# NF4 decode with six two-sided curves in place of seven factors, and a new order of the context projections around the feed-forward

**Trace summary.** How to read it: one execution, slowest core, us unless ns; L and a number is a source line. 1 busy time by engine, 2 the same in 40 slices (tenths; PEclk the granted TensorE clock), 3 DMA queues, 4 the chain that set the end, 5 groups by cost and what they waited for, 6 DMA issues and landing times.

```text
span 1053.1 us, 14607 instructions
## 1 busy us (share of the span) xinstructions
PE 924.0 (88%) x4247; PEld 449.0 (43%) x4248; DVE 831.1 (79%) x1497; ACT 644.4 (61%) x910; POOL 216.8 (21%) x146
## 2 busy tenths in 40 slices
PE   1269998998897997899999999999999886899998
PEld 1134443443343454445454544545454433344443
DVE  6999999999986455587878788787878866777676
ACT  5458777777863556776667676767766842433331
POOL 0000000000000002544444444444444630000000
PEclk9679999999998998999999999999999998999999
DMA  7622423223210102977677766677568880223211
GB/s 261 219 60 60 120 60 105 74 73 106 60 33 7 61 1 31 192 130 157 138 153 155 148 126 157 130 163 145 120 114 160 189 221 8 91 91 114 95 30 40
DMA packets 221586, 115.83 MB, mean 110 GB/s; under 512 B 203632, under 2 KB 203632, under 8 KB 221552
## 3 DMA queue, kind: packets, MB, share of 16 engines
q1 hardware_dynamic: 221552, 115.41, 45.9%
HBM read 64.01 MB, written 1.05 MB: 62 GB/s over the span
## 4 chain that ended last, share of the span: by engine, by line
issue 62%; POOL 18%; PE 15%; DVE 3%; ACT 1%; DMA 0%; POOLq 0%; SPq 0%; DVEq 0%; ACTq 0%
POOL arena L406 18%; PE psum L662 15%; ACT arena L412 1%; DMA arena<-wo 0%; DVE arena L1368 0%; POOLq L405 0%; DVE arena L1289 0%; DVE bn L1020 0%; DVE arena L1374 0%; SPq L344 0%; DVE arena L1294 0%; DVE arena L1412 0%; DVE arena L1032 0%; DVE arena L1378 0%; ACT arena L644 0%
## 5 line engine op out<-in xcount | busy, mean ns | idle before, releaser
L662 PE MATMUL psum<-arena 128*128 128x512 f16 x2640 | 606.5, 383 | 65.8 <-DVE arena L1112 19.4
L662 PEld LDWEIGHTS psum<-arena 128*128 128x128 f16 (+1 forms) x2640 | 255.0, 98 | 388.9 <-issue 87.4
L406 POOL TENSOR_TENSOR arena<-arena 128x768 f16<-128x768 f32 x128 | 215.3, 1682 | 640.7 <-ACT arena L412 640.7
L412 ACT ACTIVATE arena<-arena 128x768 f16<-128x768 f32 (+2 forms) x212 | 193.0, 925 | 91.9 <-DVE arena L1374 68.8
L609 ACT ACTIVATE arena<-psum,neg_max,rq_now 128x768 f32<-128x768 f32 x128 | 126.7, 990 | 116.7 <-DVE neg_max L1271 114.2
L438 ACT ACTIVATE arena<-arena,factor_b 128x1536 f32<-128x1536 int32 x98 | 153.9, 1572 | 71.2 <-DVE arena L1054 69.4
L1054 DVE SCALAR_TENSOR_TENSOR arena<-arena 128x768 f32<-128x768 f32 x196 | 175.8, 952 | 1.7 <-ACT arena L438 1.2
L1262 DVE TENSOR_REDUCE row_max<-psum 128x1 f32<-128x768 f32 x128 | 122.1, 954 | 67.5 <-PE psum L865 67.3
L864 PE MATMUL psum<-arena 128*128 (+1 forms) x384 | 133.4, 383 | 2.7 <-ACT arena L609 2.6
L710 PE MATMUL psum<-arena 128*128 128x512 f32 x224 | 102.0, 609 | 11.6 <-DVE arena L1172 8.2
L412 ACT ACTIVATE arena<-psum 128x512 f32 (+3 forms) x126 | 71.5, 584 | 66.1 <-PE psum L662 45.3
(11 more groups left out here) (118 smaller groups left out, 600.5 us busy)
## 6 DMA issues: line engine op xcount, KB each, us to landing
arena<-experts SPq DMA_DIRECT2D x20, 768.0 KB, 4.4
arena<-codes SPq DMA_DIRECT2D x14, 768.0 KB, 5.0
arena<-absmax SPq DMA_DIRECT2D x28, 384.0 KB, 6.9
arena<-wq SPq DMA_DIRECT2D x8, 1024.0 KB, 6.1
arena<-wo SPq DMA_DIRECT2D x16, 512.0 KB, 4.7
arena<-ctx SPq DMA_DIRECT2D x2, 1024.0 KB, 11.6
arena<-ctx_t SPq DMA_DIRECT2D x1, 2048.0 KB, 17.5
arena<-wv SPq DMA_DIRECT2D x1, 2048.0 KB, 21.9
```

Source lines behind the costliest of these rows:

```text
L406: pool.tensor_tensor(lo, probs[n % 2], hi, ALU.subtract).then_inc(probs_split, 1)
L412: nc.scalar.activation(o, i, ACT.Copy, scale=scale).then_inc(done, 1)
L662: m = nc.tensor.matmul(o, lhs(a, k), rhs(b, k), start=first and n == 0, stop=last and n == total - 1)
```

**Starting point.**

| what | value |
|---|---|
| time, median of 3 runs | 1060.32 us (1055.94 to 1064.32) |
| the profiled execution's own time | 1055.5 us |
| its span | 1053.1 us |
| mean granted clock of TensorE | 0.969 |
| busy over the span: TensorE, VectorE, ScalarE, GpSimd | 924.0, 831.1, 644.4, 216.8 us |
| busy in 211 to 260 us (49 us of the feed-forward): TensorE, VectorE, ScalarE | 43.32, 46.95, 37.22 us |
| busy in 260 to 310 us (50 us of it) | 45.58, 47.44, 38.97 us |

**Reference program.**

```python
x = x + _L0_xattn_ref(_layernorm(x), ctx_4096, ...)     # q1 = fake_quant(x1); q2 = fake_quant(x2); q1 @ q2
x = x + _L0_ffn_ref(_layernorm(x), ...)
x = x + _L1_xattn_ref(_layernorm(x), ctx_4096, ...)
x = x + _L1_ffn_ref(_layernorm(x), ...)

def dequant_nf4(q, absmax, shape):
    w = NF4_CODE[q.reshape(-1)]                         # 16 levels, -1 ... 0 ... 1
    return (w.reshape(-1, 64) * absmax[:, None]).reshape(shape)

def _L0_ffn_ref(x, ...):                                # M = 1792, width 512
    h = silu(x @ Wg.T) * (x @ Wu.T)
    return h @ Wd.T

def _L1_xattn_ref(latents, context, Wq, Wk, Wv, Wo, q_norm_w, k_norm_w):
    kv = concatenate([context, latents], axis=1)
    q, k, v = rms_norm(latents @ Wq), rms_norm(kv @ Wk), kv @ Wv
    return softmax(q @ k.T / sqrt(128)) @ v @ Wo
```

**Modification.** Decoding: a unit now takes six activations of 128x1536 on ScalarE (five squares and one absolute value, some of them of earlier ones) and six VectorE operations of the full width 128x1536, which join them with shifts and floors (`max`) to the weight. The six work buffers are single, and each activation waits for the last VectorE reader of its buffer in the unit before; the scale (`absmax`) has one buffer where it had two, and is read by the last operation. ScalarE is placed one unit ahead of VectorE. The load of a unit's codes is issued behind the load of the previous unit's scales, which waits until the unit before that is combined.

Order: the values of context tiles 0 to 5 are projected ahead of the feed-forward, tiles 6 and 7 in its first pair; keys of tiles 0 to 5 take one pair each, 6 and 7 follow the loop. The transposed context and the value weights are loaded ahead of the row-major context, and the first codes after the key weights. The transposes of the last keys shift by one tile in the part behind the loop.

```diff
-NF4_LEAD = 0.003969766543852396
-NF4_FACTORS = [
-    (-0.035814158618450165, 0.01144565548747778), (-3.722414255142212, 0.013174708932638168),
-    (-0.4697154760360718, 0.1573619842529297), (-3.2984719276428223, 0.1701432317495346),
-    (-1.0957497358322144, 0.33853575587272644), (-2.6926143169403076, 0.37515297532081604),
-    (-1.9447404146194458, 0.3761288523674011)]
-NF = len(NF4_FACTORS)
+NF4_LEAD = 0.04431173950433731
+CURVES = {"a": (0.4937722086906433, -5.309763431549072), "aa": (0.038366686552762985, 1.9168097972869873),
+          "b": (0.08440053462982178, -0.05798076465725899), "bend": (-4.777763843536377, 31.831178665161133),
+          "b1": (2.26967453956604, -1.2204375267028809), "b0": (0.17016060650348663, -0.5538099408149719)}
+CURVE_ORDER = tuple(CURVES)
+FIRST_ORDER = ("a", "bend", "aa", "b", "b1", "b0")
+BEND_FLOOR, AA_FLOOR, B1_SHIFT, SUM_SHIFT, B1_FLOOR, LAST_SHIFT = (
+    29.719388961791992, 4.17850399017334, -4.134634017944336, -18.059783935546875, 1.2400245666503906, 17.505857467651367)
+NC = len(CURVES)
+TERMS = 6
...
-        absmax_buf = [place(172, (UNIT,)), place(178, (UNIT,))]
-        square_buf = [place(184, (UNIT,)), place(190, (UNIT,))]
+        absmax_buf = place(172, (UNIT,))
+        a_buf, bend_buf, aa_buf, b1_buf = place(178, (UNIT,)), place(184, (UNIT,)), place(190, (UNIT,)), place(198, (UNIT,))
+        acc_buf = place(112, (UNIT,))
...
-            def load_unit(i, b):
+            def load_codes(i, b):
                 u = 2 * i + b
 
-                wait_past(sp, squares_ready, NF * (u - 1))
+                wait_past(sp, curves_ready, NC * (u - 1))
+                sp.dma_start(code_buf[b], codes[bass.ds(u, 1), :, :].rearrange("a p n -> p (a n)")).then_inc(codes_loaded[b], 16)
+
+            def load_absmax(u):
+
+                wait_past(sp, terms_combined, TERMS * u)
                 row = bass.ds(u, 1)
-                sp.dma_start(code_buf[b], codes[row, :, :].rearrange("a p n -> p (a n)")).then_inc(codes_loaded[b], 16)
                 for half in range(2):
-                    sp.dma_start(absmax_buf[b][half * (P // 2):(half + 1) * (P // 2), :],
-                                 absmax[row, half, :].to_broadcast((P // 2, UNIT))).then_inc(absmax_loaded[b], 16)
+                    sp.dma_start(absmax_buf[half * (P // 2):(half + 1) * (P // 2), :],
+                                 absmax[row, half, :].to_broadcast((P // 2, UNIT))).then_inc(absmax_loaded, 16)
 
             sp.dma_start(x_res, x.rearrange("(t p) n -> p t n", p=P)).then_inc(x_loaded, 16)
             for c in range(4):
                 sp.dma_start(quant_in[:, c:c + 1], quant[c:c + 1, :].to_broadcast((P, 1))).then_inc(quant_loaded, 16)
+            sp.dma_start(ctxT32, ctx_t.rearrange("(k p) n -> p k n", p=P)).then_inc(ctxT_loaded, 16)
+            sp.dma_start(wv32, wv.rearrange("(k p) n -> p k n", p=P)).then_inc(wv_loaded, 16)
             for b in range(NB):
                 sp.dma_start(ctx32[:, b * KD:(b + 1) * KD, :], ctx[b * CTX:(b + 1) * CTX, :].rearrange("(t p) n -> p t n", p=P))\
                     .then_inc(ctx_loaded[b], 16)
-            load_unit(0, 0)
-            sp.dma_start(ctxT32, ctx_t.rearrange("(k p) n -> p k n", p=P)).then_inc(ctxT_loaded, 16)
-            sp.dma_start(wv32, wv.rearrange("(k p) n -> p k n", p=P)).then_inc(wv_loaded, 16)
             sp.dma_start(wk32, wk.rearrange("(k p) n -> p k n", p=P)).then_inc(wk_loaded, 16)
+            load_codes(0, 0)
+            load_absmax(0)
             sp.dma_start(norm_in[:, :], norms).then_inc(norms_loaded, 16)
             sp.dma_start(rw32[:, :, :], router_w.rearrange("(k p) e -> p k e", p=P)).then_inc(router_loaded, 16)
             sp.dma_start(iota_in[:, :], iota).then_inc(router_loaded, 16)
 
-            load_unit(0, 1)
+            load_codes(0, 1)
             with sp.Fori(1, ITER) as i:
                 for b in range(2):
-                    load_unit(i, b)
+                    load_absmax(2 * i + b - 1)
+                    load_codes(i, b)
+            load_absmax(UNITS - 1)
...
             act.wait_ge(quant_ready, 1)
+            for t in range(TT):
+                act.wait_ge(x_normed, t + 1)
+                nc.scalar.activation(xn[:, t, :], xn[:, t, :], ACT.Identity, scale=qp[:, 0:1], bias=quant_in[:, 1:2]).then_inc(x_affine, 1)
+            act.wait_ge(ctxT_loaded, 16)
+            for k in range(KD):
+                copy(ctxT[0][:, k, :], ctxT32[:, k, :], 1.0, ctxT_hi)
+            act.wait_ge(wv_loaded, 16)
+            for k in range(KD):
+                copy(w_v[0][:, k, :], wv32[:, k, :], WSCALE, wv_hi)
+
             def ctx_to_quants(b):
                 act.wait_ge(ctx_loaded[b], 16)
                 v = ctx32[:, b * KD:(b + 1) * KD, :]
                 nc.scalar.activation(v, v, ACT.Identity, scale=qp[:, 1:2], bias=quant_in[:, 3:4]).then_inc(ctx_affine, 1)
 
             ctx_to_quants(0)
-            for t in range(TT):
-                act.wait_ge(x_normed, t + 1)
-                nc.scalar.activation(xn[:, t, :], xn[:, t, :], ACT.Identity, scale=qp[:, 0:1], bias=quant_in[:, 1:2]).then_inc(x_affine, 1)
+            for k in range(KD):
+                act.wait_ge(x_qT_psum, k + 1)
+                copy(x_qT[:, k, :], bank[4 + k][:, 0:TOK // 2].bitcast(bf16), 1.0, x_qT_ready)
             ctx_to_quants(1)
 
-            def squares(i, b, factors):
+            def curves(i, b, which):
 
                 u = 2 * i + b
-                for f in factors:
-                    if f == 0:
+                order = FIRST_ORDER if isinstance(u, int) and u == 0 else CURVE_ORDER
+                acc = accumulator(u)
+                source = {"a": code_buf[b], "b": code_buf[b], "bend": code_buf[b], "aa": a_buf, "b1": acc, "b0": acc}
+                target = {"a": a_buf, "b": acc, "bend": bend_buf, "aa": aa_buf, "b1": b1_buf, "b0": acc}
+
+                last_reader = {"a": 1, "aa": 2, "b": 3, "bend": 4, "b1": 5}
+                for j in which:
+                    name = order[j]
+                    if name == "a":
                         act.wait_ge(codes_loaded[b], 16 * (i + 1))
-
-                    wait_past(act, factors_applied, 2 * (NF * u + f - 1))
-                    nc.scalar.activation(square_buf[(NF * b + f) % 2], code_buf[b], ACT.Square, scale=0.25,
-                                         bias=factor_b[:, f:f + 1]).then_inc(squares_ready, 1)
+                    if name in last_reader and (not isinstance(u, int) or u > 0):
+                        act.wait_ge(terms_combined, TERMS * (u - 1) + last_reader[name])
+                    if name == "b" and isinstance(u, int) and u == 1:
+
+                        act.wait_ge(ln_transposed, KD)
+                    if name == "aa":
+                        act.wait_ge(curves_ready, NC * u + order.index("a") + 1)
+                    if name in ("b1", "b0"):
+                        act.wait_ge(curves_ready, NC * u + order.index("b") + 1)
+                    f = CURVE_ORDER.index(name)
+                    nc.scalar.activation(target[name], source[name], ACT.Abs if name == "bend" else ACT.Square, scale=CURVES[name][0],
+                                         bias=curve_b[:, f:f + 1]).then_inc(curves_ready, 1)
 
             def activate_gate(u):
                 act.wait_ge(gate_done, u + 1)
...
                     nc.scalar.activation(dst(h), banks[h].rearrange("p (a b) -> p a b", a=4), ACT.Copy,
                                          scale=w_qk[:, 0:1]).then_inc(k_hi, 1)
 
-            def pair(i):
-                n = i if isinstance(i, int) else 2
-                if n > 0:
-                    squares(i, 0, range(0, 2))
+            def ctx_values_hi(z):
+                values_hi(z, ctx_values(0, z), VALUE_BANKS[z])
+
+            def pair(i, last=False):
+
+                with_keys = not isinstance(i, int) or i > 0
+                activate_gate(2 * i)
+                if not last:
+                    curves(i + 1, 0, range(0, 5 if with_keys else 2))
+                if with_keys:
+                    copy_keys(i - 1)
+                else:
+                    ctx_values_hi(6)
+                if not last:
+                    curves(i + 1, 0, range(5 if with_keys else 2, NC))
+                activate_gate(2 * i + 1)
+                if with_keys:
                     norm_keys(i - 1)
-                    values_hi(i, ctx_values(0, i), (KV0, KV1))
-                    squares(i, 0, range(2, 4))
-                    activate_gate(2 * i - 1)
-                    squares(i, 0, range(4, 5))
+                else:
+                    ctx_values_hi(7)
+                if not last:
+                    curves(i + 1, 1, range(0, 2))
+                if with_keys:
                     keys_hi(i - 1, ctx_keys(0, i - 1), (KV0, KV1))
-                    squares(i, 0, range(5, NF))
-                squares(i, 1, range(0, 3))
-                if n > 0:
-                    copy_keys(i)
-                squares(i, 1, range(3, 4))
```

(286 more changed lines are left out.)

76 lines of the change are left out of this document (34 added, 42 removed).

**Predicted.** VectorE was taken to limit the feed-forward loop. The front's 6 us plus five pairs' 30 us, less 3 us for two key tiles behind the loop, gave 1060.3 - 33, about 1028 us, range 1010 to 1046.

**Outcome.** New time over old: 0.9732, so faster.

| what | before | after |
|---|---|---|
| time, median of four runs | 1059.11 us (1055.94 to 1064.32) | 1030.24 us (1029.09 to 1036.31) |
| ratio, with its 95% interval | | 0.9732 (0.9684 to 0.978) |
| span of the profiled execution | 1053.1 us | 1034.4 us |
| VectorE busy, ScalarE busy, TensorE busy | 831.1, 644.4, 924.0 us | 783.2, 622.2, 924.6 us |

The kernel is 28.9 us faster by the medians and 18.7 us by the profiled spans; the profiled execution after, 1036.3 us, is the slowest of its four, and the one before, 1055.5 us, was faster than any of its four. TensorE's busy time is the same, VectorE's is 48 us less.

A forecast was written before the change was run, and what follows sets the result against it.

The forecast's parts named there:

- the limit of the loop before: Feed-forward loop before the change: VectorE busy 94.39 of the 99 us from 211 to 310 us, ScalarE's squares waiting 20.5 us.
- a unit's decode at 10.7 us: VectorE in the loop: sixteen half-width operations, 14.4 us a unit, become six of full width at 1.78 us.
- the pair at 31 us: Two units of the feed-forward loop, 37.0 us before, were taken to need 31 us after the change.
- five pairs giving 30 us: Loop pairs one to five were each to save 6 us, 5 x 6 = 30 us.
- The chain it described: In the loop, codes landing some 9 us late, six 1.5 us activations and four operations: 29 to 31 us over two units.
- both engines' loads falling to 28 us a pair: In the loop, a pair's work was to fall to about 28 us on VectorE and 27.7 us on TensorE.
- unit 0 at 70 us and unit 2 at 104 us: Starts of gate and up: unit 0 near 70 us (73.95 before), unit 2 near 104 us (110.35 before).
- the front: The part ahead of the loop, up to gate and up of unit 2, was to give 6 us.
- a wait for the later context: Ahead of the loop, VectorE's splitting of context and value weights was to move into this wait; no separate size given.
- The last pair: The loop's final pair of units, after pairs one to five, was to give nothing.
- the two key tiles behind the loop: Key tiles done after the loop, mostly under the layernorm, were to take 3 us back.
- The way to be wrong on the slow side: Single buffers and late codes run ScalarE, codes and VectorE serially: pair above 37 us, 1073 us; slower by over 1%: 0.03.

**Why the prediction was right, and where its terms were off.**

The main cause of the gain is the number of VectorE operations in the decode: sixteen half-width ones a unit before (about 14 us), six full-width ones after (10.5 us). Three runs show it. With VectorE's cost put back in the new order (two neutral operations more a unit, which also hold the next scales and codes back) the kernel took 1070.0 us, no faster than the 1062.5 us measured beside it. With the decode shortened in the old order (two of the seven factors left out, and ScalarE not the limit) it took 1036.9 us, 23.2 us less than the kernel before, where the whole change gave 28.9. And with TensorE's removed matmuls done again in each of the six pairs with keys of the new kernel it took 1036.4 us, with the pair unchanged at 32.6 us. The order of values and keys had little part in what was measured: the run with VectorE's old cost in the new order lies 7.5 us above the kernel before, and up to attention's first scores the profile with the shortened decode in the old order is ahead by 22.0 us, the changed kernel by 23.8. The room that the order makes on TensorE shows only once the codes come earlier: with them sent for first a pair took 30.9 us, less than the 32.2 us of TensorE's own work in a pair of the old order. No run had the codes first with the values still in the loop.

The Trainium skill, "VectorE: DVE Perf Modes", section "The TRN2 errata", says that an operation on SBUF data pays a fixed cost for each instruction, so that larger ones pay relatively less. For one operation the trace agrees: 768 columns took 952 ns and 1536 took 1755 ns, 149 ns less than twice as much. In a row it does not show, and there the measurement decides: halves started every 0.87 us, two in 1.74 us, and full ones every 1.75 us (four in 7.01 us). So the width saved nothing here; the saving is less work, eight full widths down to six.

Step by step:

- The forecast named VectorE as the limit of the loop before, busy 94 of 99 us. That holds: taking two factors, about 7 us a pair, from it in the old order brought the pair from 37.0 to 33.4 us, where TensorE's own work stops it.
- It priced a unit's decode at 10.7 us and the pair at 31 us, five pairs giving 30 us. The unit was right (10.5 us), the pair was mis-sized: 32.6 us, and 22.1 us from five pairs. The chain it described (codes 9 us late, six activations of 1.5 us, four operations of 1.78 us) is there, but its terms add up to 25 us and not to the 29 to 31 that it gave; the 4 to 6 us between had no term. What it left out stands in the same queues. Measured, it is 8.5 us from a combined unit to the codes, 7.6 us of five curves, 2.1 us of key copies and square, and 14.8 us of VectorE with five operations of the decode, the key norms, gating and key splitting: 33.0 us. With the codes sent for ahead of the scales the pair took 30.9 us and the kernel 1021.4 us, which confirms that link.
- It counted on both engines' loads falling to 28 us a pair, TensorE's by the values that leave. TensorE's fall was real (27.4 us busy in a pair of 32.6), but not what set the pair, as the repeated matmuls show. It was spent as waiting, 3.0 us for the key norms and 1.6 us for the decode.
- It had unit 0 at 70 us and unit 2 at 104 us. They came at 73.3 and 108.2 us, so the front gave 2.1 us in place of 6. VectorE had normed the rows at 55.8 us (42.0 before). The forecast put the splitting of the context and the value weights into a wait for the later context, and that wait did not exist: VectorE split without a pause from 22.4 to 31.5 us, and neither it nor ScalarE waited for the context's load. Then the first value tile stood ahead of the sums too (1.3 and 2.0 us of waits and 1.3 us of work on VectorE), and the sums that began at 27.1 us before began at 40.9. Three more value tiles stood on TensorE behind that (57.8 to 73.3 us), so that gate and up waited for TensorE and not for the decode, which was done at 71.5 us.
- Not in the forecast at all was TensorE's clock ahead of the loop. The early value tiles kept the engine at work, and it was granted 1.00 from 26 to 79 us, where it had idled 19.4 us before and was granted 0.67 and 0.76; unit 0's gate and up took 7.03 us in place of 9.97.
- The last pair gave 1.0 us where nothing was forecast, and the two key tiles behind the loop took 1.4 us where 3 were forecast.
- The way to be wrong on the slow side, a pair above 37 us by the single buffers and the late codes, did not come; the same ring cost 2.0 us a pair, on the mean of five, against the run with the codes sent for first.

The forecast was 1028 us with a range of 1010 to 1046, and 1030.2 us was measured. The cause and the direction were forecast; that the sum came within 2 us is partly luck: the pairs and the front gave 12 us less than forecast in the profiles, the last pair and the tail 2.6 us more, and up to attention's first scores the profiles show 23.8 us of the 33 that were forecast. The medians show 28.9 us; the 5 us between, which bring the time near the forecast, are not placed, as only one execution of each kernel was profiled.

**What to carry to other kernels.**

When the busiest engine of a loop is relieved, look for the ring that now sets the period: follow one iteration from a buffer's release through the DMA, each engine's queue in program order, and back to the release, and add everything that stands in those queues, not only the chain that is meant. A load behind another load's wait in the same queue inherits that wait; changing two lines of such a queue was worth about 1% here. Work moved off an engine that is not the limit becomes waiting, and shows as idle time in its timeline.

**What the runs showed of the hardware.**

With the codes sent for first, TensorE was granted 1.00 up to 197.8 us and then 0.78 and 0.50 in the next stretches of 2 us; 0.50 is its lower level, 1.2 GHz, and the 16 gate and up matmuls took 8.83 us in place of 7.13. It had been busy but for a wait of 1.9 us for VectorE just before. This came back in four pairs of the loop and took 1.7 us of what the earlier codes gave in each. In the changed kernel a wait of 1.6 us in the same place was followed by 7.13 us at full clock.

The length of the wait just before does not decide it alone. In the kernel before, two down products stood behind a wait of 2.5 us for VectorE each: the one at 137.0 us took 5.40 us with a granted clock of 0.67, the one at 211.1 us took 3.70 us with 1.00. The changed kernel has such falls too: behind the waits for the key norms, from 231.6 to 238.5 us and from 264.0 to 271.0 us, it was granted 0.76.

The Trainium skill, "TensorE: Matmul & The Clock Gate", section "HAM oscillation", tells of loops in which a wait in each round makes the next burst of matmuls start at the lower clock. The trace with the codes sent for first agrees in that the fall comes once in a pair, behind the pair's wait. It differs in that the burst does not start at the lower clock: the mean of its first 2.2 us is 0.78, and 0.50 comes in the 2 us after.
